# Order of the counting products in the dst-ordered stage of a two-layer graph network kernel

**Profile.** The page is one execution under the profiler, slowest core; times in us unless marked ns, Lnnn a source line. Parts: engine busy times, 40 slices in busy tenths (PEclk is TensorE's granted clock), DMA queues, the critical chain, the costliest instruction groups (busy, mean ns, idle before and its releaser), DMA issues. The chain is left out here.

```text
span 3053.5 us, 90332 instructions
## 1 busy us (share of the span) xinstructions
PE 2669.1 (87%) x22735; PEld 2100.8 (69%) x22736; DVE 2046.3 (67%) x9832; ACT 1066.8 (35%) x2227; POOL 1891.3 (62%) x2587
## 2 busy tenths in 40 slices
PE   5869999999999999599999967788888888888876
PEld 5637777777777777377777755677777777777766
DVE  6968888888888888477787755344444444444437
ACT  6314444444444444244444432222222222222212
POOL 1017777777777777654444452677777777777750
PEclk8779999999999999799999988899999999999997
DMA  5012222222222222188899861222222222222251
GB/s 194 5 40 48 47 47 47 46 48 46 47 46 47 47 47 47 47 219 226 226 226 227 225 191 41 54 53 52 52 52 52 53 53 53 52 52 52 52 38 47
DMA packets 583653, 247.82 MB, mean 81 GB/s; under 512 B 506238, under 2 KB 553496, under 8 KB 583336
## 3 DMA queue, kind: packets, MB, share of 16 engines
q1 hardware_dynamic: 418304, 101.65, 16.2%
q0 software_dynamic: 54816, 97.94, 12.3%
q10 hardware_dynamic: 110472, 47.49, 5.4%
HBM read 151.83 MB, written 101.41 MB: 83 GB/s over the span
## 5 line engine op out<-in xcount | busy, mean ns | idle before, releaser
L938 POOL DMA_INDIRECT edge_in_src_order<-u,place x832 | 807.0, 970 | 282.0 <-issue 245.6
L1465 POOL DMA_INDIRECT a_rows<-src_table,idx x832 | 785.8, 944 | 312.9 <-issue 227.3
L1547 ACT ACTIVATE h<-ps_h 128x512 f32<-128x512 f32 x208 | 124.2, 597 | 827.7 <-PE ps_h L1519 827.7
L1514 PE MATMUL ps_h<-a_rows,ident 128*128 128x512 f32 x416 | 234.8, 646 | 191.5 <-DMA a_rows<-src_table,idx 191.5
L1154 POOL COPY m_s<-m 128x144 f32 x832 | 233.1, 323 | 245.7 <-PE ps_pre L1201 245.0
L1528 PE MATMUL ps_s<-ohd_f,h 128*128 128x128 f32 x1664 | 361.1, 307 | 0.0
L1482 DVE TENSOR_TENSOR hsumT<-hsumT,ps_s 128x128 f32 x832 | 238.9, 287 | 180.9 <-issue 85.5
L1177 DVE TENSOR_TENSOR_SCAN top<-same,top,ps_net 96x512 f32<-96x512 bf16 x207 | 264.1, 1276 | 98.0 <-PE ps_net L1208 97.7
L1490 DVE COPY idx<-src_s 128x4 int32 (+1 forms) x208 | 35.2, 170 | 394.9 <-DMA a_rows<-src_table,idx 391.8
L1519 PEld LDWEIGHTS ps_h<-bpart,dstT_b 128*128 128x128 f32 x1664 | 219.6, 193 | 100.9 <-issue 100.7
L996 DVE CUSTOM_DVE_ANT_0 junk<-ps_cnt,ohlo_a 128x128 bf16<-128x128 f32 x832 | 191.8, 286 | 126.8 <-PE ps_cnt L1047 126.1
(11 more groups left out here) (266 smaller groups left out, 5773.8 us busy)
## 6 DMA issues: line engine op xcount, KB each, us to landing
u_in<-edge_in_src_order SPq DMA_DIRECT2D x208, 192.0 KB, 3.4
running_max<-row ACTq DMA_DIRECT2D x208, 192.0 KB, 4.1
rowt<-src_row SPq DMA_DIRECT2D x208, 130.0 KB, 3.7
key_in<-edge_keys SPq DMA_DIRECT2D x832, 2.0 KB
attr_in<-edge_attributes SPq DMA_DIRECT2D x832, 8.0 KB
edge_in_src_order<-u,place POOLq DMA_INDIRECT x832
a_rows<-src_table,idx POOLq DMA_INDIRECT x832
edge_attributes<-in_edge_attr ACTq DMA_DIRECT2D x8, 784.0 KB, 14.9
```

What stands on the lines that cost most here:

```text
L938: pool.indirect_dma_start(u_d, bass.IndirectOffsetOnAxis(place[:, u, j:j + 1], 0), ur[:, u, j, :], None).then_inc(sent[u], 16)
L1465: pool.indirect_dma_start(a_rows[:, u, j, :], None, a_d, bass.IndirectOffsetOnAxis(idx[:, u, j:j + 1], 0)).then_inc(got[u], 16)
L1514: m.matmul(ps_h[k][:].rearrange("p j d -> p (j d)"), ident[:], a_rows[:, u].rearrange("p j d -> p (j d)"), start=True, stop=False, skip_gr ...
```

**Timings so far.**

| what | value |
|---|---|
| median of 3 runs | 3070.01 us (3067.21 to 3071.12) |
| the profiled execution's own time | 3055.29 us |
| its span in the trace | 3053.5 us |
| whole span, busy: PE / DVE / ACT / POOL | 2669.1 / 2046.3 / 1066.8 / 1891.3 us |
| 500 to 1200 us (inside the stage), busy: PE / PEld / DVE / ACT / POOL | 700.00 / 511.86 / 614.35 / 326.94 / 532.53 us |
| granted TensorE clock in that stretch | 1.00 |
| DMA share in that stretch | 0.24 |

**Task.**

```python
msg = relu(msg_1[row] + msg_2[col] + msg_e)      # row = src, col = dst; msg_e = edge_attr @ W_me.T + b_me
msg = relu(msg @ W_net.T + b_net)
agg = segment_max(msg, row, N_NODES)             # the maximum per src node
out = x @ W_o1.T + b_o1 + (agg @ W_o2.T + b_o2)
x = layernorm(x + out)
...                                              # second layer: gelu MLP per edge, segment_sum over dst, MLP per node
```

**Patch.** The four products of `prior` with `ohlo` (over 128 partitions) are issued first, and now start the accumulation (the first one opens the whole bank, `start=(j == 0)`). The eleven products over 64 partitions follow, and the last of them closes. The waits are split: those for `prior` and for a free `ps_cnt` stand ahead of the first four products, those for `new` and `rank_p` behind them. The number of products is the same.

```diff
                         def count(i, u, n):
                             k = u % 2
+                            pe.wait_ge(prior_ready, i + 1)
+                            wait(pe, place_chain, 4 * (i - 1))
+                            for j in range(4):
+                                m.matmul(ps_cnt[k][:, j, :], prior[:, k, j, :], ohlo[:, u, j, :], start=(j == 0), stop=False, skip_group_check=True)
+                            pe.wait_ge(new_taken, i + 1)
                             wait(pe, next_ready, 3 * i)
-                            wait(pe, place_chain, 4 * (i - 1))
-                            pe.wait_ge(new_taken, i + 1)
-                            pe.wait_ge(prior_ready, i + 1)
-                            for j in range(4):
-
+                            for j in range(4):
+                                if j > 0:
+                                    m.matmul(ps_cnt[k][:, j, :], hiT[:, u, j, :], new[:, u, j - 1, :], start=False, stop=False, skip_group_check=True)
                                 for q in range(2):
-                                    m.matmul(ps_cnt[k][:, j, :], hiT[:, u, j, :], rank_p[:, u, q, :], start=(q == 0), stop=False)
-                                if j > 0:
-                                    m.matmul(ps_cnt[k][:, j, :], hiT[:, u, j, :], new[:, u, j - 1, :], start=False, stop=False)
-                                mm = m.matmul(ps_cnt[k][:, j, :], prior[:, k, j, :], ohlo[:, u, j, :], start=False, stop=True)
+                                    mm = m.matmul(ps_cnt[k][:, j, :], hiT[:, u, j, :], rank_p[:, u, q, :], start=False, stop=(q == 1), skip_group_check=True)
                             mm.then_inc(cnt_ready, 1)
```

**Effect.** The kernel needs nearly the same time, 0.43% less.

The changed kernel takes 3057.64 us (median of 6, 3050.75 to 3061.61) against 3070.19 us (6 runs) for the kernel before, a ratio of 0.9957 with a 95% interval of 0.9946 to 0.9967: 12.5 us or 0.43% faster. Forecast were 3069 us and no difference.

The account below looks back on a forecast made before the run. GpSimd's back-to-back scatters were taken to set the stage's pace, about 1063 us for 208 groups. Freed TensorE time counted for nothing and earlier place saved 0 to 3 us, giving 3069 us, range 3062 to 3076 us.

Parts of the forecast that it names:

- GpSimd's scatters pace the stage: In the scatter stage: scatters run back to back, 972 ns plus a 306 ns gap each, about 1063 us for 208 groups.
- The 125 us that a stage paced by TensorE would have given: Rival in the scatter stage: with TensorE as pacer, 208 x 0.6 gives 125 us, a time near 2945 us.
- TensorE's counting would fall from 1.68 us to some 1.0 us a group: Counting on TensorE: grouping wide and narrow products leaves one or two holes, taking 0.6 to 0.7 us off every group.
- none of this could shorten a scatter: GpSimd's scatters in the stage: the TensorE time taken away shortens neither a scatter (972 ns) nor its gap (306 ns).
- The sum of 0 to 3 us: Whole saving in the scatter stage: only earlier place helps, by 0 to 3 us in all.
- late places and gaps: Waits before scatters: at most 4.6 us of late places in the stretch and a gap or two while the stage fills.
- The way to slower: Scatter stage: idling TensorE gets less clock than 1.00, falls behind GpSimd; near 3085 us. Slower by over 0.2%: chance 0.06.

**Why the prediction was wrong.**

The prediction had five steps. A scatter in what follows is the indirect DMA by which GpSimd sends 128 rows, four for a group.

That GpSimd's scatters pace the stage held. Their idle gap stayed at 0.30 us, and the freed time of TensorE became waits: between 500 and 1200 us ScalarE waits in every group for scatters to land, TensorE 0.67 us a group behind it. The 125 us that a stage paced by TensorE would have given are nowhere.

That TensorE's counting would fall from 1.68 us to some 1.0 us a group held: it is 1.00 us in the changed kernel's timeline.

That none of this could shorten a scatter, a term put at nothing, was the step that failed. The prediction took the 972 ns of a scatter (500 to 1200 us) as a property of the scatter. It is a mean over a floor and a tail: in the kernel before the 832 scatters had a minimum of 954 ns, a median of 958 and a maximum of 1336. What stands over 957 ns adds up to 10.8, 19.3 and 17.5 us in three traces of the kernel before, and to 6.4, 8.7, 6.9 and 6.7 us in four of the changed kernel. The stage without this part is 1048.7 to 1050.3 us in all ten traces taken, of five kernels (these two, one in which wide and narrow products alternate again, and two with a step of VectorE moved), and the rest of the kernel is 1988.8 to 1994.8 us. So the main cause of the measured gain is that the scatters are lengthened less. In the one set of runs where both kernels' traces show the large difference, the scatters' busy time fell from 813.7 to 802.9 us, 10.8 us, the idle time from 281.7 to 281.5 us, and the median time from 3061.05 to 3051.11 us, 9.9 us. For the first measured 12.5 us the traces show less: they are of executions 4.5 us apart, of which 4.4 us are in the scatters' durations.

Why they are lengthened less is shown in part. In the kernel before, TensorE's side made a group every 5.05 us (ScalarE's copies of `new` start 5.05 to 5.06 us apart until the buffers of `u` are full), and four undisturbed scatters with their gaps take 4 x (0.957 + 0.305) = 5.05 us. Two loops of nearly the same length slide slowly past each other: the lead of a group's `place` (the row numbers that the scatter needs) over its first scatter grew from 1.0 to only 11.9 us by the 201st of 208 groups of the first trace, and reached its limit of about 14 us after some 128 and 150 of the 208 groups in the other two. On the way the scatters pass through, and linger in, positions against VectorE's instructions in which they take up to 1.3 us and more. In the changed kernel the engines that feed the scatters made a group every 4.65 to 4.71 us in groups 20 to 35 of its four traces, with VectorE busy for 95.5 of the 100 us from 300 to 400 us of the first, so about 0.4 us a group of the 0.68 us taken from TensorE became slack. It reaches the limit after 40 to 50 groups, and the position then stays fixed, one where the third scatter of each group is longer (977 ns in the mean of the first trace, the others 959 to 961). From the 51st group on its scatters lose 0.024 to 0.030 us a group. Reaching the limit is not enough by itself: the two traces of the kernel before that reach it still lose 0.08 and 0.06 us a group behind it. That the changed kernel came to rest at a good position was luck: nothing in the prediction asked for it.

That the position matters was shown by moving it. With VectorE writing `place` ahead of three small operations, so that its one-hots start 0.3 us later against the scatters, the changed kernel took 3057.15 us instead of 3050.91, its scatters 811.5 us instead of 803.1, and its idle gaps the same 281.7 us. With `place` ahead of two of the three, a shift of 0.2 us, it took 3048.25 us, where 3 to 12 us more had been forecast. So the effect is real, and which positions are bad could not be worked out from the wandering traces. It was not tried to take VectorE's one-hots away or to give them another source. That it is mostly they rests on where the lengthened scatters lie: of the 10.8, 19.3 and 17.5 us in the traces of the kernel before, only 1.2, 2.6 and 2.1 us are in scatters with no one-hot under them. The small operations around them are not ruled out: three of them changed places in the runs above, and a scatter of 1.17 us had one-hots under its first 0.05 us alone.

The Trainium skill, "SBUF — State Buffer", in the box on the "DVE blocks DMA" trap under "SBUF: two separate sides", says that GpSimd writes the descriptors of its DMAs itself and is locked out of a port pair while VectorE runs an operation that uses both ports. The traces agree that VectorE can delay a DMA that GpSimd issues (1.26 us where 0.96 is usual). That the one-hots are operations of that kind no run here shows, and a scatter with one-hots under all of it took 0.96 us at one position and 1.26 us at another.

The sum of 0 to 3 us was therefore short of a term. Of late places and gaps it was right (the idle time changed by 0.2 us); the term left out is 4 to 11 us by the traces. The sum was nearer where the same pair was timed again: ratios of 0.9991 and 0.9998 in two sets of runs, 0.9957 and 0.9965 in two others. The changed kernel took 3057.6, 3046.5, 3050.9 and 3051.1 us in them, the kernel before 3070.2, 3049.2, 3051.5 and 3061.1, a spread twice as wide. Why the kernel before takes 10 to 20 us more in some sets than in others stays open. Its first timed runs, at 3070 us, have no trace, since the profiled execution beside them took 3055.29 us; in the set at 3049 us the traced execution took 3061.79 us and lost 19.3 us to lengthened scatters, and what the other eleven, at 3043 to 3053 us, lost is not known. The three later sets ran on three chips, so the chip may be part of it.

The way to slower, less clock for a TensorE that idles, did not come: the granted clock was 1.00 in the changed kernel too from 300 to 1180 us. The range was 3062 to 3076 us, and the time lay 4.4 us below it.

**What to carry to other kernels.**

Where an engine is full with back-to-back instructions, compare the mean of its instruction with the minimum and median before calling it a floor: mean less median, times the count, is time that another engine's timing may take or give. Here two loops of nearly equal period on different engines passed slowly through bad positions; slack in the one that feeds fixed the position, and whether the fixed position was a good one had to be measured (802 to 805 us of scatters at two of them, 811.5 us at a third). Differences of this kind move with the set of runs, so a change worth 0.1 to 0.4% needs the pair timed in more than one set before it is believed.

**What the runs showed of the hardware.**

GpSimd's indirect DMA of 128 rows of 384 bytes takes 0.957 us and 0.30 us of issue, and where it falls against VectorE's operations single ones take 1.2 to 1.7 us (maximum 1.727, with the one-hots 0.3 us later), while a scatter fully under one-hots may also be untouched (0.96 us). VectorE is held up too: its one-hots take 0.23 to 0.25 us each as a rule and some of them up to 0.49 us. In the last trace of the kernel before, 219 of 2441 one-hots took over 0.33 us, and 217 of these ended within 0.03 us of the end of a scatter; of the others 12% did. So a one-hot that is held up is let go as the scatter ends.

Products over 64 and over 128 partitions that alternate cost TensorE a hole of about 0.11 us before the wide load and 0.07 us behind it; grouping the 15 of a group by kind took the counting from 1.68 to 1.00 us.
